# Silu's table loaded behind the chosen exponentials, and two warm-up products taken out, in an attention and expert layer

**Profile.** The page is one execution under the profiler, slowest core; times in us unless marked ns, Lnnn a source line. Parts: engine busy times, 40 slices in busy tenths (PEclk is TensorE's granted clock), DMA queues, the critical chain, the costliest instruction groups (busy, mean ns, idle before and its releaser), DMA issues.

```text
span 63.3 us, 1378 instructions; the slowest of 8 cores (62.3 to 63.3 us)
## 1 busy us (share of the span) xinstructions
PE 55.8 (88%) x461; PEld 35.6 (56%) x461; DVE 39.3 (62%) x140; ACT 40.6 (64%) x123; POOL 24.6 (39%) x65
## 2 busy tenths in 40 slices
PE   4999889999999999999999879999998999997000
PEld 1335256789999997997543233317245536776000
DVE  0002433367998878385999899989154636458930
ACT  0632078899702998998448879499999998611000
POOL 6970000003330326233197449990000299602820
PEclk9999999999999999999999999999999999999955
DMA  0798943999999999998300000000000000000022
GB/s 0 201 156 173 271 127 84 270 285 375 417 339 246 295 295 310 305 321 339 124 21 0 0 10 5 0 0 0 0 0 0 10 0 0 0 0 10 0 83 83
DMA packets 3543, 8.16 MB, mean 129 GB/s; under 512 B 464, under 2 KB 2256, under 8 KB 3024
## 3 DMA queue, kind: packets, MB, share of 16 engines
q1 hardware_dynamic: 3104, 7.48, 38.6%
q10 hardware_dynamic: 432, 0.59, 3.5%
HBM read 7.81 MB, written 0.26 MB: 127 GB/s over the span
## 4 chain that ended last, share of the span: by engine, by line
PE 55%; ACT 13%; DVE 12%; DMA 10%; issue 2%; SPq 1%; POOL 1%; POOLq 1%; ACTq 0%
DMA xT<-in_xT 10%; PE bank L975 8%; PE bank L996 7%; PE bank L896 5%; PE bank L858 4%; PE bank L887 4%; PE bank L984 4%; PE bank L911 4%; ACT reluT L376 3%; PE bank L878 3%; PE bank L1013 3%; PE bank L869 3%; DVE idx L631 3%; PE bank L959 3%; PE bank L825 2%; PE bank L921 2%
## 5 line engine op out<-in xcount | busy, mean ns | idle before, releaser
L258 POOL TENSOR_TENSOR rstd<-mv,minus_half 128x1 f32<-128x1 f32 x12 | 6.6, 558 | 15.5 <-DVE mv L596 15.5
L289 POOL TENSOR_SCALAR place<-iota,slot 128x256 fp32r<-128x256 f32 x8 | 7.3, 916 | 7.7 <-ACT slot L426 7.7
L825 PE MATMUL bank<-const-bfloat16-1.0 128*128 128x512 bf16 x29 | 9.3, 449 | 0.8 <-PEq L1170 0.8
L975 PE MATMUL bank<-wgv,xg 128*32 128x512 f32 x64 | 8.1, 600 | 0.5 <-ACT xg L431 0.5
L354 ACT ACTIVATE feat<-bank,negmax 128x128 f32<-128x128 f32 x16 | 4.6, 374 | 2.0 <-DVE negmax L550 2.0
L550 DVE TENSOR_REDUCE negmax<-bank 128x4 f32<-128x512 f32 x4 | 2.8, 692 | 4.6 <-PE bank L858 4.6
L825 PEld LDWEIGHTS bank<-const-bfloat16-1.0 128*128 128x128 bf16 x29 | 2.8, 111 | 4.9 <-issue 4.0
L250 POOL TENSOR_TENSOR resid<-x_tok,b2r 128x256 f32<-128x256 f32 x2 | 1.5, 727 | 9.8 <-DMA b2r<-in_b 9.8
L681 DVE SCALAR_TENSOR_TENSOR yehl<-bank,slot,yehl 128x128 fp32r<-128x128 f32 x8 | 2.8, 350 | 3.6 <-ACT yehl L447 3.6
L996 PE MATMUL bank<-wdn,hT 128*32 128x128 f32 x128 | 4.9, 277 | 0.0
L376 ACT ACTIVATE reluT<-bank,cols 128x128 f32<-128x128 f32 x16 | 4.6, 371 | 0.3 <-PE bank L911 0.3
(11 more groups left out here) (112 smaller groups left out, 127.5 us busy)
## 6 DMA issues: line engine op xcount, KB each, us to landing
wgv<-in_wgv SPq DMA_DIRECT2D x4, 1024.0 KB, 15.7
wdn<-in_wdn SPq DMA_DIRECT2D x4, 512.0 KB, 15.2
xT<-in_xT SPq DMA_DIRECT2D x2, 128.0 KB, 4.7
wf<-in_W ACTq DMA_DIRECT2D x1, 256.0 KB, 6.4
x_tok<-in_x SPq DMA_DIRECT2D x2, 128.0 KB, 6.8
wf<-in_wf SPq DMA_DIRECT2D x1, 256.0 KB, 6.4
out<-outs SPq DMA_DIRECT2D x2, 128.0 KB, 2.1
w_qk<-in_w_qk ACTq DMA_DIRECT2D x1, 192.0 KB, 3.3
```

Source lines behind the costliest of these rows:

```text
L258: pool.tensor_tensor(rstd[n][b][:, t:t + 1], mv[n][b][:, t, 1:2], minus_half[:, t:t + 1], ALU.pow).then_inc(s_rstd[b][t], 1)
L289: pool.tensor_scalar(place[b][:, q, :], iota[:], slot[b][:, 0, q:q + 1], None, ALU.is_equal).then_inc(s_place[b], 1)
L825: pe.matmul(ps(b, n), warm[:, 0:P], warm, start=True, stop=True)
L975: op = pe.matmul(ps(b, q % 2)[j * CAP:(j + 1) * CAP, :], xg[b][:, e * CAP:(e + 1) * CAP], wgv[:, e].rearrange("p n f -> p (n f)"), start=T ...
```

**Starting point.**

| what | before |
|---|---|
| time, median of 3 (lowest to highest) | 64.9 us (64.69 to 65.0) |
| profiled execution: its time / its span | 65.14 us / 63.3 us |
| spans of the 8 cores | 62.3 to 63.3 us |
| granted TensorE clock, mean by core | 0.975 to 0.995 |
| TensorE busy | 55.8 us, 88% of the span |
| ScalarE busy | 40.6 us, 64% |
| VectorE busy | 39.3 us, 62% |
| chain that ended last | TensorE 55%, ScalarE 13%, VectorE 12%, DMA 10% |

**Task.**

```python
def layer(x):                                   # 16 sequences x 256 tokens x 128
    x = layernorm(x + attention_and_ffn(x))     # random-feature attention, then a dense FFN
    return layernorm(x + experts(x))

def experts(h):                                 # E = 16 experts, cap = 32 tokens each
    logits = silu(h @ router_w1) @ router_w2
    probs = softmax(logits.T, axis=-1)          # each expert over the 256 tokens
    weights, idx = top_k(probs, 32)             # each expert picks its 32 tokens
    weights = weights / (weights.sum(-1) + 1e-9)
    xin = h[idx]                                # 16 x 32 x 128
    gate = silu(einsum("ecd,edf->ecf", xin, w1))
    value = einsum("ecd,edf->ecf", xin, w2)
    out = einsum("ecf,efd->ecd", gate * value, w3) * weights
    return zeros(256, 128).at[idx].add(out)
```

**Modification.** A one-element Silu is put on ScalarE right behind sequence 0's chosen exponentials; the table load that it needs comes with it, ahead of it, and the first `gate_silu` then finds its table loaded. On TensorE the two `keep_warm` products between `gate_value(0, 0)` and `gather(0, 1)` are gone. The number of table loads stays the same.

```diff
@@ scalar @@
                     op = act.activation(slot[b][j * CAP:(j + 1) * CAP, n, :], by_quad[:, j, :], ACT.Copy)
                 op.then_inc(s_slot[b], 1)
+
+            def ready_silu():
+
+                act.activation(first_exp[:], minus_half[:, 0:1], ACT.Silu)
 
             def gathered(b, half):
                 act.wait_ge(s_g[b], half + 1)
@@ the order on scalar @@
             row_sums(0)
             slots(0, 0)
             chosen_exps(0)
+            ready_silu()
             gathered(0, 0)
             high_part(1, 1)
             gate_silu(0, 0)
@@ the order on tensor @@
             keep_warm(0, 3, 4)
             gather(0, 0)
             gate_value(0, 0)
-            keep_warm(0, 3, 2)
             gather(0, 1)
             gate_value(0, 1)
             transpose_hidden(0, 0)
```

**Predicted.** Bound by a closed loop of three engines behind the first gather's copy: 1.1 us lost at its head, partly given back on TensorE and ScalarE, about 0.7 us staying through VectorE's index row; 65.6 us predicted, range 65.2 to 66.1.

**After the run.** Change in run time: +1.4%.

The changed kernel is slower: 66.03 us as a median of 4 runs (65.77 to 67.31), against 64.8 us (64.69 to 65.0, 4 runs) of the kernel before. The ratio is 1.0137, with a 95% interval of 1.0082 to 1.0191, which is 0.9 us with bounds of 0.5 and 1.2 us. The two medians lie 1.2 us apart, just inside the bounds.

What follows compares the result with a forecast made beforehand.

Steps and rivals of the forecast that it cites:

- What came back on ScalarE: First gate Silu, no longer waiting for its table, follows the gate products at once; its VectorE product moves only 0.75 us.
- the term that was mis-sized: On TensorE, removing the two warm-up products gives back 0.54 us, so the second gather comes only some 0.6 us later.
- up to 0.15 us of slack at the spread: TensorE's spread of sequence 1's indices waits for VectorE's last index row, with 0.15 us of slack at most.
- The clock held, as forecast: TensorE idles 1.6 us instead of 0.5 us before the gate products; no drop of the granted clock expected.
- The prediction's price for a drop: Should TensorE's granted clock drop after its idle time, a further microsecond would be lost.
- The way to the other side: Load hides in ScalarE's wait, exponentials ending a microsecond earlier; removed 0.54 us of warm-up comes through: 64.5 us; faster 5%.

**Why the prediction was right: a hidden table load was put in front of the copy that everything waits for.**

The main cause of the measured outcome, a slower kernel with a ratio of 1.0137 (interval 1.0082 to 1.0191), is the place of the table load. Ahead of the copy of the first gather it delays that copy by 1.06 us on every core, and 0.76 us of this reach the end (24.90 us from the chosen exponentials to the last output, against 24.14 us). With the load and its one-element Silu moved one place down, behind the copy, and the warm-up products still out, that distance was 24.15 to 24.19 us: 0.02 us are left of the 0.76. Some 0.07 us of that fall come from the last index row of sequence 1 on VectorE, which took 0.29 us in that kernel and 0.36 us before, for a reason that stays open. At the first product on VectorE, ahead of that row, the two places cost 0.72 and 0.10 us. The distance accounts for 1.2% of the time, which lies inside the interval. The prediction was slower, 65.6 us with a range of 65.2 to 66.1, and the median was 66.03 us.

- **The load cannot hide where it was put.** The prediction had it start right behind the exponentials, take 1.28 us and hold up the copy by 1.1 us. It started 0.02 us behind them, took 1.28 us, and the copy came 1.06 us later. ScalarE had only 0.36 us of idle time there before. The one-element Silu was put at 0.2 us; it takes 0.20 us, but the copy starts 0.11 us behind its start, so the two overlap by 0.09 us. The Trainium skill, "ScalarE: Activation LUTs", section "What ACT_TABLE_LOAD costs", gives about 93 ns for the overlap of operations back to back; the 0.09 us of this trace agree. The same section of the Trainium skill puts the load at about 1283 ns, which the trace shows, and adds about 1380 ns of drain for each switch. Here the load starts 0.02 us after the exponentials end and the Silu 0.01 us after the load, so no such drain shows, and the measurement decides: the switch costs 1.28 us.
- **What came back on ScalarE.** Before, the load ran beside the gate products, and Silu started 0.39 us behind their end (38.98 to 39.37 us). The prediction took that as given back, and had the first product on VectorE 0.75 us later; Silu started 0.06 us behind the end (39.80 to 39.86 us), so 0.33 us came back, and the product came 0.72 us later. This is why 1.06 us at the copy are not 1.06 us at the end.
- **What came back on TensorE: the term that was mis-sized.** The prediction gave the removed products their 0.54 us in the chain, and had the second gather only 0.6 us later. They gave back 0.34 us: from the first gate products to the second are 2.07 us with them and 1.73 us without, since the gather takes 0.67 us right behind the gate products and 0.47 us behind the warm-up products. With the load left in its old place the removal also gave back 0.34 us at that point. The end of the second gather moved by 0.70 us (from 3.28 to 3.98 us behind the exponentials' start).
- **Which engine carries the delay.** The prediction said VectorE, through the index row of sequence 1, with up to 0.15 us of slack at the spread. VectorE it was: TensorE was done at 42.82 us and the spread started at 42.92. The 0.15 us was no slack but the way from the end of the row to the start of the spread, and it is 0.15 us in both kernels. As slack it would have left 0.6 us of the 0.75, and not the 0.7 that the prediction added up; that its sum came out near 0.76 is in part luck. The row's end moved by 0.76 us, 0.72 from the product on VectorE and 0.04 from the row's own operation, which took 0.40 us in place of 0.36. TensorE's own path moved by 0.70 us, so the two were nearly level, and the mis-sized term changed nothing.
- **The removal is worth nothing by itself.** Taken out alone, the products left the time where it was (ratio 1.002, interval 0.9978 to 1.0062), and TensorE stood idle for 0.36 us before the spread. Beside the moved load they are worth 0.20 us: with the load moved and the products kept, the last output came 25.10 us behind the exponentials.
- **The clock held, as forecast.** TensorE stood idle for 1.52 us. The stretches of the changed kernel (busy us and count by engine, granted clock, DMA share, GB/s):

```profile
37.20:38.70 1.50, 0.01 (x1) 0.00 (x0) 1.50 (x6) 1.49 (x4) 1.42 (x3) 1.00 0.00 0
38.70:42.90 4.20, 4.09 (x30) 1.22 (x31) 3.43 (x16) 2.31 (x7) 3.55 (x9) 1.00 0.02 6
```

  The granted clock is 1.00, that is 2.4 GHz, in the idle stretch and behind it. The prediction's price for a drop, a further microsecond, is shown by no run. Filling the idle time with four warm-up products left the gate products at 1.06 us and the ratio at 1.0138.
- **The way to the other side.** For a faster kernel the exponentials would have had to end a microsecond earlier on the core that sets the time. On all eight cores of the kernel before, the copy came 0.77 to 0.78 us behind the exponentials' start, so no core had the room. And a load that hid wholly would have gained next to nothing at the first product on VectorE: in the kernel before, VectorE's own work ahead of that product ended at 39.73 us, and the product started at 39.78.

```profile
39.33 0.40 DVE L620 MAX8 val<-left 16x8 f32<-16x256 f32 x1
```

- **The size.** Against the kernel before, the forecast was 0.7 us, the path in the trace gives 0.76 us, and the ratio gives 0.9 us with bounds of 0.5 and 1.2. The span of a core, as a mean over the executions that the ratio counts, is 63.5 us with the change and 62.7 us without it (from the later runs of the kernel before), 0.8 us. What the ratio has above the path was not traced; the start of each core's work scatters by more than that (the exponentials began at 35.88 to 36.70 us before and at 35.76 to 36.48 after).

**What to carry to other kernels.**

Loading a table early pays only where the engine is idle for the whole load; look at the idle time in front of the next operation (here 0.36 us for a load of 1.28 us), and at whether that operation releases another engine. A load that stands right behind the operation that others wait for, and runs beside their work, can be nearly free: in its old place it let Silu start 0.39 us behind the gate products in place of 0.06, and VectorE was busy with other work nearly all of that time, while moving it up by one copy cost 0.76 us net. Before a filler is counted as a gain, see which engine ends last at the next meeting point, and what of its time the neighbour takes over.

**What the runs showed of the hardware.**

- A table load of ScalarE took 1.28 us, started 0.02 us behind the activation before it, and was followed 0.01 us later by the next one.
- Two 512-column warm-up products that show 0.54 us in the chain gave back only 0.34 us when taken out, since the four gather products behind them went from 0.47 to 0.67 us. Why the gather is slower there was not tried.
- From the chosen exponentials to the last output, 24 us with four engines, the eight cores agree within 0.05 us in the profiled execution of each kernel but the one with the filled gap (0.06 us). The start of the exponentials scatters by 0.7 to 0.8 us over the cores in the profiles before and after, so a change of 0.1 us can be read from such a distance where the times, with an interval of half a per cent on either side, cannot show 0.3 us.
- The same small operation on VectorE, the last index row of sequence 1, took 0.28 to 0.29 us with the load behind the copy, 0.35 to 0.37 us in the two kernels with the load in its old place, and 0.40 to 0.41 us in the three with the load ahead of the copy, on all cores alike. GpSimd's addition beside it starts 0.00 to 0.01 us behind the row's start in the first, about 0.08 us behind it in the second, and 0.19 us ahead of it in the third. Whether that is the cause is open; it was not tried.
